# Counting stage with the high one-hots on the stationary side, edge lists loaded in 112 and 15 rows, table products issued ahead of the use lists

### What does this kernel compute?

```python
edge_index = jnp.stack([src, dst])
x = _layernorm(x + _L0_gnn_ref(x, W, attn, src, dst))            # attention, 4 heads of 64
x = _layernorm(x + _L1_gnn_ref(x, edge_index, edge_weight, ...)) # 3 layers of weighted sums
x = _layernorm(x + _L2_gnn_ref(x, src, dst, edge_weight, W, b))
x = _layernorm(x + _L3_gnn_ref(x, edge_attr_8, W, b, edge_index))

def _L0_gnn_ref(h, W, attn, edge_src, edge_dst):
    for hd in range(H):
        z = h @ W[hd].T                                          # the table of the first layer
        s_src, s_dst = z @ a_src, z @ a_dst                      # a score of each node, two kinds
        e = leaky_relu(s_src[edge_src] + s_dst[edge_dst])
        ...                                                      # softmax over the edges of a node
        outs.append(segment_sum(alpha[:, None] * z[edge_src], edge_dst))
```

### What was edited?

Three things change. In the counting, the marks of the high part are laid out with the 50 values of one edge column side by side and become the stationary operand; the marks of the low part keep their layout (one column of 64 has a step of 208 elements) and become the moving operand, so the result is 50 x 64 in place of 64 x 50. The high marks of a half are now written by one broadcast comparison over 128 x 208 x 50 elements in place of 50 comparisons of 208, and the low marks are written first. In the loads, the 127 full rows go as one transfer of 112 rows and one of 15 on the same queue, and the incomplete last row as one transfer on GpSimd's queue in place of two on the queue of the list. In `first_table`, TensorE does the 25 table products ahead of the products of the use lists.

```diff
@@ module level @@
+EVEN = EFULL // 16 * 16
-EVEN = 16
@@ build @@
-        of_high = [flat(t[:, :, :]).bitcast(BF16)[:, 0:HIGH * CPH].rearrange("p (n c) -> p n c", c=CPH) for t in (big, x)]
+        of_high = [flat(t[:, :, :]).bitcast(BF16)[:, 0:HIGH * CPH].rearrange("p (c n) -> p c n", n=HIGH) for t in (big, x)]
+        iota_b = sb("iota_b", [P, HIGH], BF16, pre)
...
             def load(engine, name, to, first, landed):
-                left = ETAIL - first
-                whole = left // EVEN * EVEN
-                e = EFULL * EC + first
-                engine.dma_start(to[0:EFULL, :], A[name][first:e].rearrange("(p c) -> p c", c=EC)).then_inc(landed, 16)
-                engine.dma_start(to[EFULL:EFULL + 1, 0:whole].rearrange("p (a c) -> p a c", a=EVEN),
-                                 A[name][e:e + whole].rearrange("(p a c) -> p a c", p=1, a=EVEN)).then_inc(landed, 16)
-                engine.dma_start(to[EFULL:EFULL + 1, whole:left],
-                                 A[name][e + whole:E].rearrange("(p c) -> p c", p=1)).then_inc(landed, 16)
+                for p0, p1 in ((0, EVEN), (EVEN, EFULL)):
+                    engine.dma_start(to[p0:p1, :], A[name][p0 * EC + first:p1 * EC + first].rearrange("(p c) -> p c", c=EC)).then_inc(landed, 16)
+
+            def load_rest(engine, name, to, first, landed):
+                engine.dma_start(to[EFULL:EFULL + 1, 0:ETAIL - first],
+                                 A[name][EFULL * EC + first:E].rearrange("(p c) -> p c", p=1)).then_inc(landed, 16)
@@ GpSimd @@
+                pool.wait_ge(s_cleared, 1)
+                load_rest(pool, "dst", key_dst, 0, s_last_key)
                 nc.gpsimd.memset(a_diag[:, :, :], 0.0).then_inc(s_pool, 1)
...
+                load_rest(pool, "src", key_src, 0, s_last)
+                load_rest(pool, "dst", key_next, 1, s_last)
+                load_rest(pool, "edge_weight", weight, 0, s_last)
                 pool.wait_ge(s_pool, 10)
@@ VectorE @@
-                dve.wait_ge(s_keys, 48)
+                dve.wait_ge(s_keys, 32)
+                dve.wait_ge(s_last_key, 16)
+                dve.wait_ge(s_pool, 5)
+                last(nc.vector.tensor_copy(iota_b[:, :], iota[:, 0:HIGH]))
...
                 for k in range(HALVES):
                     cols = slice(k * CPH, (k + 1) * CPH)
-                    for of, number, count in ((of_high[k], high_b, HIGH), (of_low[k], low_b, LOW)):
-                        for n in range(count):
-                            ins = nc.vector.tensor_scalar(of[:, n, :], number[:, cols], float(n), None, ALU.is_equal)
-                        ins.then_inc(s_marked, 1)
-                dve.wait_ge(s_edges, 144)
+                    for n in range(LOW):
+                        ins = nc.vector.tensor_scalar(of_low[k][:, n, :], low_b[:, cols], float(n), None, ALU.is_equal)
+                    ins.then_inc(s_marked, 1)
+                    nc.vector.tensor_tensor(of_high[k][:, :, :], high_b[:, cols].rearrange("p (c a) -> p c a", a=1).broadcast_to([P, CPH, HIGH]),
+                                            iota_b[:, :].rearrange("p (a n) -> p a n", a=1).broadcast_to([P, CPH, HIGH]),
+                                            ALU.is_equal).then_inc(s_marked, 1)
+                dve.wait_ge(s_edges, 96)
+                dve.wait_ge(s_last, 48)
@@ TensorE, counting @@
-                        nc.tensor.matmul(by_number[:, :], of_low[k][:, :, c], of_high[k][:, :, c],
+                        nc.tensor.matmul(by_number[:, :], of_high[k][:, c, :], of_low[k][:, :, c],
                                          start=k + c == 0, stop=k == HALVES - 1 and c == CPH - 1)
...
                 for odd in range(2):
-                    last = nc.tensor.matmul(by_node[odd * LOW:(odd + 1) * LOW, :], ident[0:LOW, 0:LOW], by_low[:, odd::2],
+                    last = nc.tensor.matmul(by_node[odd * LOW:(odd + 1) * LOW, :], by_high[:, :], ident[0:HIGH, odd:HIGH:2],
                                             start=True, stop=True)
@@ first_table, TensorE: this block moves from behind the use lists to ahead of them @@
+            pe.wait_ge(s_weights, 1)
+            for t in range(NT):
+                if t >= 3:
+                    pe.wait_ge(s_row, t - 2)
+                for k in range(KC):
+                    last = nc.tensor.matmul(prod[t % 3][:, 0:HZ + H], xT[:, k, t * P:(t + 1) * P], w_sb[:, k, :],
+                                            start=k == 0, stop=k == KC - 1)
+                last.then_inc(s_prod, 1)
             pe.wait_ge(s_begun, 1)
             nc.tensor.matmul(wide[2][:, 0:TUSES], v["every_b"][:, :], v["begun_t"][:, :], start=True, stop=True).then_inc(s_pe, 1)
...
```

More of the change, by code:

```diff
@@ L187, in build @@
         low_b = sb("low_of_node", [P, EC], BF16, pre)
-        of_high = [flat(t[:, :, :]).bitcast(BF16)[:, 0:HIGH * CPH].rearrange("p (n c) -> p n c", c=CPH) for t in (big, x)]
+        of_high = [flat(t[:, :, :]).bitcast(BF16)[:, 0:HIGH * CPH].rearrange("p (c n) -> p c n", n=HIGH) for t in (big, x)]
+        iota_b = sb("iota_b", [P, HIGH], BF16, pre)
         of_low = [flat(acc[:, :, :]).bitcast(BF16)[:, 0:LOW * CPH].rearrange("p (n c) -> p n c", c=CPH),
                   sb("low_one_hots", [P, LOW, CPH], BF16, pre)]
-        by_low = sb("count_by_low", [LOW, HIGH], F32, pre)
+        by_high = sb("count_by_high", [HIGH, LOW], F32, pre)
         counts = sb("counts", [P, NT], F32, pre)
@@ L235, in build @@
         with ExitStack() as ps, stage(
-            "s_cleared", "s_keys", "s_edges", "s_table", "s_const", "s_pool", "s_chain", "s_dve", "s_pe", "s_rest", "s_marked",
-        ) as ((s_cleared, s_keys, s_edges, s_table, s_const, s_pool, s_chain, s_dve, s_pe, s_rest, s_marked), block):
+            "s_cleared", "s_keys", "s_last_key", "s_edges", "s_last", "s_table", "s_const", "s_pool", "s_chain", "s_dve", "s_pe", "s_rest", "s_marked",
+        ) as ((s_cleared, s_keys, s_last_key, s_edges, s_last, s_table, s_const, s_pool, s_chain, s_dve, s_pe, s_rest, s_marked), block):
             sums = ps.enter_context(nc.psum_tensor("sums", [P, 1], F32))
-            by_number = ps.enter_context(nc.psum_tensor("by_number", [LOW, HIGH], F32))
+            by_number = ps.enter_context(nc.psum_tensor("by_number", [HIGH, LOW], F32))
             by_node = ps.enter_context(nc.psum_tensor("by_node", [P, NT], F32))
@@ L340, in _ @@
                 last(nc.vector.tensor_copy(unordered[:, :], sums[:, 0:1]))
-                last.step(nc.vector.tensor_copy(by_low[:, :], by_number[:, :]))
+                last.step(nc.vector.tensor_copy(by_high[:, :], by_number[:, :]))
                 dve.wait_ge(s_const, 2)
@@ L1387, in _ @@
             last.then_inc(s_pe, 1)
[L1388 to L1395, removed]
         @block.scalar
```

### What did one profiled run look like?

One profiled execution on the slowest core, in us unless ns is written; L12 is line 12 of the kernel. 1 busy time (PEld: TensorE's weight loads), 2 busy tenths in 40 slices (PEclk: granted clock), 3 DMA queues, 4 the chain that ended last, 5 costly groups with the idle time before them and its releaser, 6 DMA issues. The chain is left out here.

```text
span 3630.8 us, 44341 instructions
## 1 busy us (share of the span) xinstructions
PE 2790.2 (77%) x8778; PEld 1653.6 (46%) x8778; DVE 1598.7 (44%) x5003; ACT 1248.1 (34%) x3705; POOL 1294.1 (36%) x1396
## 2 busy tenths in 40 slices
PE   5666667771676667699989998999799976766663
PEld 5455555551333333444544464455555653333331
DVE  4258887876566666500020002000512235555556
ACT  0169999990566666300030003001411132000002
POOL 0347777701677777200010000000000004777773
PEclk9978888885876676799999999999899986667766
DMA  1334544442433333253424342431233313333332
GB/s 60 92 92 135 142 134 135 138 135 71 119 106 106 106 106 106 80 166 127 138 83 143 119 159 66 138 123 55 84 119 109 114 40 95 105 104 105 105 105 84
DMA packets 283608, 394.58 MB, mean 109 GB/s; under 512 B 50641, under 2 KB 198715, under 8 KB 283067
## 3 DMA queue, kind: packets, MB, share of 16 engines
q1 hardware_dynamic: 225008, 273.25, 23.0%
q0 software_dynamic: 58176, 119.09, 12.6%
q10 hardware_dynamic: 264, 0.43, 0.0%
HBM read 296.59 MB, written 96.02 MB: 108 GB/s over the span
## 5 line engine op out<-in xcount | busy, mean ns | idle before, releaser
L499 POOL DMA_INDIRECT gathered_sums<-node_table,src_of_use x440 | 417.4, 949 | 1273.7 <-PEq L505 1140.0
L1077 PE MATMUL dense<-adj_tiles,acc 128*128 128x512 f32 (+1 forms) x2100 | 811.0, 548 | 7.7 <-DMA adj_tiles<-adjacency 7.7
L1077 PEld LDWEIGHTS dense<-adj_tiles,acc 128*128 128x128 f32 x2100 | 399.4, 190 | 414.1 <-issue 288.4
L955 PE MATMUL adj<-pick_lo,pick_hi 128*128 128x200 f32 x1632 | 439.3, 417 | 182.2 <-ACT pick_hi L944 117.4
L511 PE MATMUL total_g<-gathered_sums,select_sums 128*128 128x256 f32 x880 | 378.4, 553 | 181.6 <-DVE select_sums L519 87.0
L1628 PE MATMUL total<-gathered,select 128*128 128x260 f32 x880 | 369.0, 538 | 168.1 <-DVE gathered L1643 88.6
L1605 POOL DMA_INDIRECT gathered<-z_table,src_of_use x440 | 418.7, 952 | 190.9 <-issue 91.1
L955 PEld LDWEIGHTS adj<-pick_lo,pick_hi 128*128 128x128 f32 x1632 | 344.0, 236 | 277.7 <-ACT pick_hi L944 196.7
L984 POOL DMA_INDIRECT big<-src_scores,big x416 | 393.6, 946 | 164.9 <-issue 126.2
L1589 ACT ACTIVATE gathered<-gathered,xT 128x65 f32<-128x65 f32 x1320 | 361.8, 339 | 187.1 <-DMA gathered<-z_table,src_of_use 183.6
L1167 DVE COPY xT<-dense 128x512 f32<-128x512 f32 (+1 forms) x42 | 26.4, 628 | 857.5 <-PE dense L1083 857.5
(11 more groups left out here) (270 smaller groups left out, 2380.0 us busy)
## 6 DMA issues: line engine op xcount, KB each, us to landing
adjacency<-run SPq DMA_DIRECT2D x816, 100.0 KB
adj_tiles<-adjacency SPq DMA_DIRECT2D x60, 1280.0 KB
adj_tiles<-adjacency SPq DMA_DIRECT2D x45, 960.0 KB
rows_of_matrix<-adjacency SPq DMA_DIRECT2D x20, 1280.0 KB
rows_of_matrix<-adjacency SPq DMA_DIRECT2D x15, 960.0 KB
gathered<-z_table,src_of_use POOLq DMA_INDIRECT x440, 2.8
gathered_sums<-node_table,src_of_use POOLq DMA_INDIRECT x440, 2.8
big<-src_scores,big POOLq DMA_INDIRECT x416
```

The lines of the kernel that those rows point to most:

```text
L499: pool.indirect_dma_start(gathered[:, u % RING, 0:D], None, node_d, bass.IndirectOffsetOnAxis(ap=src_of_use[:, u:u + 1], axis=0)).then_inc ...
L955: nc.tensor.matmul(sums[u % BANKS][:, 0:WLO], pick_hi[:, n, i, :], pick_lo[:, u % LRING, :], start=True, stop=True).then_inc(s_prod, 1)
L1077: last = nc.tensor.matmul(sums[(j % 2) * KC + f][:, 0:n], acc[:, t, f * P:(f + 1) * P], a_buf[:, k % ABUF, t % TSET, 0:n], start=t == 0, s ...
```

### What were the times without the change?

| | us |
|---|---|
| time, median of 3 runs | 3632.98 (3631.66 to 3634.70) |
| time of the profiled execution | 3632.51 |
| its span | 3630.8 |
| destination list ready, first conversion on VectorE | 23.4 |
| first counting product | 39.1 |
| last marks done, next VectorE work | 53.0 |
| last counting product ends | 105.9 |
| count of the first rows done | 110.3 |
| `first_table` begins | 117.7 |
| weights of the scores ready (ScalarE) | 119.9 |
| table products, first start and last end | 134.35, 159.8 |
| first scatter of scores (GpSimd) | 138.0 |
| use lists done on VectorE | 140.3 |
| first VectorE work of the next stage | about 177 |

### Faster or slower?

The edit saved 0.9% of the run time.

The changed kernel takes 3599.02 us (median of 4 runs, 3597.49 to 3602.85) beside 3632.32 us for the kernel before: 33.3 us less, a ratio of 0.991 with a 95% interval of 0.9892 to 0.9927. The profiled execution is the longest of the four, 3602.85 us, so its far end lies some microseconds late.

The account below looks back on a forecast made before the run. The prediction took TensorE's counting as the limit where the change acts. It subtracted 40 us for counting and 12.5 us for the first table from 3633 us, giving about 3581 us, between 3562 and 3606.

Parts of the forecast that it names:

- Loads: Before counting: destination list, split into 112 and 15 rows, there near 9 us; marking starts some 14 us earlier.
- Marks: Counting on VectorE: broadcast comparison about 10.9 us against 6.2 before; half one ready near 28 us, half two near 47.
- Pace of the products: Counting on TensorE: 161 ns falls to about 90 ns, ending near 66 us instead of 105.9, 40 us saved.
- the likely case: Counting products: 161 ns put down mostly to the stationary side, about 90 ns expected with contiguous weights.
- Table products ahead of the use lists: In first_table: table products start without 14.3 us of use lists ahead, scatters move forward as much; stage saves 12.5 us.
- The strongest way to be slower: Counting: strided moving operand sets 205 ns, last row no earlier than the list; kernel 3642 us; slower given chance 0.02.

### Why was the forecast right in direction and too high in size?

**Main cause of what was measured.** The kernel got 33.3 us faster (3632.3 to 3599.0) because three stretches at its start got shorter: the wait for the destination list (19.0 us to 2.5), the stream of counting products (161 ns from one to the next, now 127.6) and the stage `first_table` (58.5 us to 48.1). Put back one at a time, the loads, the layout and marks of the counting, and the order of the table products make the stage behind `first_table` begin 16.5, 9.3 and 8.5 us later, together 34.2 of the 35.6 us that the two traces differ by there. The loads are the largest of the three. In median time the three kernels lie 12.7, 8.0 and 6.5 us above the changed one. The kernel before, measured beside them, was itself at 3631.2, 3631.2 and 3627.1 us and not at 3632.3; taken against it they give back 13.9, 9.1 and 11.7 us. So the medians bear out the traces only to some microseconds each. The forecast was 3581 us, a gain of 52.

**Loads: right, and a little better than forecast.** The forecast had the destination list ready near 9 us in place of 23.4; it was ready at 6.9. The rows of the stretch in which the four lists move show why, before and after (busy time of TensorE, its weight loads, VectorE, ScalarE, GpSimd; granted clock, DMA share, GB/s):

```profile
4.00:20.00 16.00, 0.00 (x0) 0.00 (x0) 0.32 (x4) 0.00 (x0) 0.42 (x2) 1.00 0.07 24
```

```profile
3.00:9.00 6.00, 0.00 (x0) 0.00 (x0) 3.18 (x12) 0.00 (x0) 5.91 (x16) 1.00 0.66 186
```

Before, 7% of the 16 DMA engines were busy and 24 GB/s moved; after, 66% and 186 GB/s, and some 0.8 of the 1.1 MB moved in those 6 us are the four lists (206 KB each). 0.07 x 16 is 1.1 engines, where 127 rows went as one transfer; with 112 and 15 rows 0.66 x 16 is 10.6. The Trainium skill says the same in "DMA: Bandwidth & Descriptors", section "Why a DMA increments its semaphore by 16 and not by 1": the number of engines is the largest up to 16 that divides the slowest dimension, hence one for 127 partitions; the trace agrees. With the loads alone put back the kernel again waited 19.4 us for the list at 0.07 and 23 GB/s; that run also put the last row back on the list's queue.

**Marks: right in price, and partly lucky in time.** The broadcast comparison was forecast at 10.9 us for 10,400 elements and took 11.0; the first half of the marks was forecast for 28 us and stood at 27.7. A list at 9 us and the two steps of marking (7.9 and 10.9) already make 27.8, with nothing for the conversions between them, which took 1.9 us (6.8 to 8.7); that the list came 2.1 us sooner than forecast made up for it.

**Pace of the products: the step that failed.** The forecast put most of the 161 ns between products down to the strided weights and expected 90 ns once they were contiguous; it was 127.6 ns, so counting ended at 80.6 us and not at 66. Loads, marks and pace together won 25.3 us there where 40 had been counted: 11.4 us by the earlier first product, which held, and 13.9 by the pace, where 29 had been counted. These 15 us are most of the 19 by which the forecast (52 us) was too high. It had noticed the strided moving operand, but priced it at nothing in the likely case. It had also compared the lengths of single weight loads, 272 ns for 64 strided columns and 121 for 128 contiguous ones; loads overlap, so their length is not the pace (272 against 161 ns), and in the changed kernel contiguous loads of 50 columns are 144 ns long at a pace of 127.6. The runs give all four layouts:

| weights | moving operand | ns from one product to the next |
|---|---|---|
| 64, strided | 50, strided | 161 |
| 64, strided | 50, contiguous | 161 |
| 50, contiguous | 64, strided | 127.6 |
| 50, contiguous | 64, contiguous | 38 to 40 |

The 161 ns came back with the counting alone put back, so they did not hang on the old loads. The first two rows being equal shows that the costs of the two reads do not add and the slower one sets the pace. An estimate, if all of the pace is column reads: 161 / 64 = 2.5 ns for a strided weight column, 127.6 / 64 = 2.0 ns for a strided moving column; each side was measured strided at 64 columns as the limit, and at no other number. Making one side contiguous uncovers the other. Only with both contiguous does the pace fall to 40 ns (about 53 ns in the first microseconds of each half and 29 after), and that kernel took 3585.8 us, 13.3 us less than the changed one, although its low marks then cost 14.0 us a half in place of 8.1. The Trainium skill, in "Advanced Engine Details and Errata", section "SBUF Cachelines", says that accesses which each fall in a different 16-byte line are penalised. A step of 208 bf16 elements (416 bytes) does so at every column, and the runs agree for both operands.

**Table products ahead of the use lists: gain nearly right, path wrong.** The forecast was 12.5 us, with the use lists as the last to finish; the stage shrank from 58.5 to 48.1 us, 10.4 us, of which the order itself is 8.5 us by the kernel that had only the order put back. The use lists ended 40.6 us into the stage (133.1 us) where 44.8 had been forecast, because their 32 products took 7.2 us and not 11: that estimate had used the 340 ns of the slow part of the old trace, and most of them now ran at about 170 ns. The end was set by GpSimd's scatters, the last issued at 135.5 us. The forecast had moved them forward by as much as the table products, and they did start 14.4 us sooner relative to the stage (5.9 us after its begin, 20.3 before). But all 25 then took 38.1 us from first start to last end in place of 32.2, so 5.9 of the 14.4 us were lost. The use lists ended sooner than forecast and the scatters later; that these two errors nearly cancel is luck. A further 1.9 us of the 10.4 lie behind the last scatter (6.06 us idle before, 4.14 after); they are not due to the order, and their cause stays open.

The first scatter lasts 5.77 us in place of 1.66, and three near the end 1.75, 1.75 and 1.33 where 0.96 is usual. With the 3 MB load of x moved out of the way the first still took 5.77 us. It runs beside VectorE's sixteen comparisons in every kernel with the new order and ends 0.91 to 1.01 us behind the last of them; with the old order, where the comparisons are over 9 us before it, it takes 1.58 to 1.66 us. The Trainium skill, in "SBUF — State Buffer", section "Who interferes with whom", says that a `tensor_scalar` of VectorE in a two-port mode keeps GpSimd off a shared pair of ports for the whole instruction. The comparisons are `tensor_scalar`, 0.56 us for 816 elements where `tensor_tensor` takes 1.0, and the ends in the traces fit that; no run took them away alone, so it stays the likely cause. The three later long scatters run beside another kind, `tensor_tensor` steps of VectorE over 816 f32 values (1.0 us each), as the 1.58 and 1.66 us ones do; what slows these was not tested. Work on VectorE as such does not do it: in the adjacency loop GpSimd's gathers take 0.95 us each while VectorE is busy 84% of the time.

**After the stage: a little was given back.** 35.6 us ahead at its end became 34.4 us at the adjacency loop. The windows of TensorE show the granted clock (length of the window, busy time and count, clock, DMA share, GB/s), first before, then after:

```profile
188.00:190.00 2.00, 2.00 (x4) 0.50 0.02 7
190.00:192.00 2.00, 2.00 (x5) 0.61 0.04 0
192.00:196.00 4.00, 4.00 (x13) 1.00 0.00 0
```

```profile
152.00:154.00 2.00, 2.00 (x3) 0.50 0.05 17
154.00:156.00 2.00, 2.00 (x4) 0.50 0.04 0
156.00:158.00 2.00, 2.00 (x4) 0.50 0.00 0
158.00:160.00 2.00, 2.00 (x7) 0.96 0.00 0
```

Both come out of an idle stretch of TensorE (27.7 us before, 24.8 after) at half the full clock (1.2 of 2.4 GHz). Before, the products begin at 187.5 us and full clock is back near 191.5; after, they begin at 152.0 and it is back near 158. So about three more products of 408 columns run at 0.68 us in place of 0.34, which is 1.0 of the 1.2 us. Why full clock came back later is not shown. The last 1.1 us, down to the 33.3 us of the medians, lie within the spread of the runs.

**The way to the other side.** The strongest way to be slower was said to be that the strided moving operand sets the pace, at 205 ns, and that the list comes no sooner. The first half of this was the right mechanism at the wrong price: the moving side does set the pace, at 127.6 ns, since a strided moving column costs 2.0 ns (the estimate above) and not the 3.2 (161 / 50) that the old pace would give if it were the moving side's. The second half did not happen: the list came 16.5 us sooner.

### What carries over to other kernels?

Where a stream of small products has both operands strided, its pace shows only the slower read; change one side and the other becomes the limit, so price each side by itself, best by a run with one contiguous, before counting a gain. A row count that no number from 2 to 16 divides, as 127, is worth splitting (112 + 15) where a load of a few hundred KB stands at the head of a chain: here the list came at 6.9 us in place of 23.4. When a stage's work is reordered, look at which engines will now run beside each other: GpSimd's scatters moved up by 14.4 us, the first one beside VectorE's comparisons, and gave 4.1 us of it back on that one and 5.9 in all.

### What did the hardware show that was not expected?

- Strided reads of bf16 with a step of 416 bytes held a stream of small products to 161 ns each with 64 strided weight columns and to 127.6 ns with 64 strided moving columns (2.5 and 2.0 ns a column, an estimate), and the two did not add; contiguous, 50 and 64 columns together took 38 to 40 ns on the mean.
- That contiguous stream went at about 53 ns a product for its first microseconds and at 29 after, in the second half with the granted clock at 0.50 and then 1.00; the strided one showed no such step.
- An indirect scatter that usually takes 0.96 us took 5.77 to 5.85 us beside VectorE's comparisons, and in six traces ended 0.91 to 1.01 us behind the last of them.
- The granted clock of a window does not always tell TensorE's pace. In the kernel before, 408 bf16 columns took 340 ns each at 130 to 134 us with 1.00 in that window. In the changed kernel such a product took 340 ns from 124.3 us on, where the column reads 0.50, and 25 of them had been loaded in the 4.27 us before, about 170 ns each.
